# Macaron stages: scores and P*V in bursts of eight heads, one norm chain, one reversed-half rotary product, and a new order of all parts

### What is the reference?

```python
def local_attention(q, k, v):                # 16 heads of 64, windows of 32
    ...
    sim = jnp.einsum('bhwie,bhwje->bhwij', bq, bk2) * QK_SCALE
    sim = jnp.where(mask, -jnp.finfo(sim.dtype).max, sim)
    attn = jax.nn.softmax(sim, -1)
    out = jnp.einsum('bhwij,bhwje->bhwie', attn, bv2)

def attn_layer(x, Wqkv, qs, ksc, Wo):
    qkv = x @ Wqkv
    ...
    q = l2norm(q) * qs
    k = l2norm(k) * ksc
    ...
    q = q * cos * scale + rotate_half(q) * sin * scale
    k = k * cos * inv + rotate_half(k) * sin * inv
    out = local_attention(q, k, v)
    return out.transpose(0, 2, 1, 3).reshape(b, n, INNER) @ Wo

def ffn_layer(x, g, bln, W1, b1, W2, b2):
    xn = (x - mu) / jnp.sqrt(var + 1e-05) * g + bln
    a, gate = jnp.split(xn @ W1 + b1, 2, -1)
    return a * jax.nn.gelu(gate, approximate=False) @ W2 + b2

# _L0_ffn_ref: six layers, dimension 128
for i in range(DEPTH):
    x = attn_layer(shift_tokens(x), Wqkv[i], q_scale[i], k_scale[i], Wo[i]) + x
    x = ffn_layer(shift_tokens(x), ln_g[i], ln_b[i], W1[i], b1[i], W2[i], b2[i]) + x

# the whole, x of 4 x 512 x 128
x = x + 0.5 * _L0_ffn_ref(_layernorm(x, axis=-1), ...)
x = x + _L0_attn_ref(_layernorm(x, axis=-1), ...)      # ALiBi attention, 16 heads of 8
x = x + 0.5 * _L0_ffn_ref(_layernorm(x, axis=-1), ...)
```

### What does the change do?

In the table of slots one start per step takes the place of the fixed period, and all slots are new. The score matmuls of a step are issued in two bursts of eight heads (before: eight units of two heads), each over both score banks, with the two heads of a pair on the two halves of the rows in turn; P*V comes in two bursts of eight heads (before: four of four), and the transposed probabilities have four buffers instead of two. In the four-tile phase Q's and K's norms of all heads go through one chain; the three-tile phase keeps two. The rotary product with the swapped halves is one DVE operation over a reversed view instead of two. Both copies of V run on DVE (before: one on ACT). The cast of the next layer's weights and the normalisation of the feed-forward part move from DVE to GpSimd. The reciprocals come in two groups of eight heads instead of four of four. The diff is cut to these parts; the slots are shown in part.

```diff
@@ -118,162 +118,153 @@
 PIPELINE = {
-    TPS: (21.19, {
-        ("in", 0): {"PE": 51.56, "ACT": 61.78, "DVE": 0.00},
-        ("qkv", 0): {"PE": 54.59, "ACT": 66.36},
...
-        ("s", 0): {"PE": 74.22, "DVE": 25.69},
-        ("exp", 0): {"ACT": 91.13},
-        ("s", 1): {"PE": 74.91, "DVE": 25.69},
-        ("exp", 1): {"ACT": 91.42},
-        ("rden", 0): {"DVE": 27.19},
-        ("nrm", 0): {"POOL": 107.92},
...
+    TPS: ([0.0000, 16.8736, 33.9433, 50.9987, 67.9880, 85.0633, 102.0026, 119.1030, 136.1116, 153.1867, 170.2600,
+         187.3745, 204.4540, 221.5540, 238.4787, 255.5816, 272.6513, 289.6555, 306.5920, 323.6608, 340.7878,
+         357.8399, 374.8075, 392.0775], {
+        ("in", 0): {"PE": 0.0000, "ACT": 4.8150, "DVE": 1.4649},
+        ("qkv", 0): {"PE": 0.9274, "ACT": 6.9601},
...
+        ("norm", 0): {"DVE": 13.7947, "ACT": 20.3252},
+        ("newton", 0): {"DVE": 18.5599},
+        ("kn", 0): {"POOL": 22.5631},
...
+        ("s", 0): {"PE": 25.7473, "DVE": 27.9676},
+        ("exp", 0): {"ACT": 35.6812},
+        ("s", 1): {"PE": 34.7488, "DVE": 28.6603},
+        ("exp", 1): {"ACT": 39.9148},
+        ("rden", 0): {"DVE": 36.8992},
+        ("nrm", 0): {"POOL": 42.2704},
...
+        ("split", 0): {"POOL": 20.3526},
+        ("tables", 0): {"POOL": 20.2112},
...
+    WT: ([0.0000, 18.4773, 36.9547, 55.4320, 73.9093, 92.3182, 110.8640, 129.3413, 147.8187, 166.2933, 184.7733,
+         203.2507, 221.7280, 240.2053, 258.6827, 277.1600, 295.6373, 313.9853], {
+        ("in", 0): {"PE": 0.5769, "ACT": 0.3933, "DVE": 0.0000},
...
-    period, parts = PIPELINE[tiles]
-    at = [(slots[engine] + period * g, part, k, g) for (part, k), slots in parts.items() if engine in slots
+    starts, parts = PIPELINE[tiles]
+    at = [(slots[engine] + starts[g], part, k, g) for (part, k), slots in parts.items() if engine in slots
           for g in range(tiles * DEPTH)]
...
-    return [4 * (u // 2) + u % 2, 4 * (u // 2) + u % 2 + 2]
+    return [2 * u, 2 * u + 1]
@@ -338,8 +329,12 @@
...
     SLOTS_O = 2
-    SLOTS_F = 2 if T == TPS else 3
+    SLOTS_F = 2
     KT_SLOTS = 3
+    SU = PAIRS // 2
+    SLOTS_P = 4
+    NORMS = 1 if T == TPS else 2
+    NH = 2 // NORMS
     with ExitStack() as ctx:
@@ -423,12 +418,15 @@
...
         N_TA, N_TP, N_F = 4, GROUPS, 5
-        N_O, N_OF = GROUPS + 1, 3
+        N_PV, N_O, N_OF = 2, 3, 3
         SHIFT, XNT, GATE, LIN, OUT = range(N_F)
...
             return ap.rearrange("p (h d) -> p h d", d=DH)
+
+        def halves(ap):
+            return ap.rearrange("p (h s d) -> p h s d", s=2, d=DH // 2)
@@ -549,19 +547,22 @@
...
                 elif part == "kn":
-                    pool.wait_ge(norm_ready, 2 * g + k + 1)
+                    pool.wait_ge(norm_ready, NORMS * g + (k + 1 if NORMS == 2 else 1))
                     pool.wait_ge(rot_ready, 4 * g + 2 * k + 1)
...
                 elif part == "nrm":
-                    pool.wait_ge(rden_ready, GROUPS * g + k + 1)
+                    pool.wait_ge(rden_ready, 2 * g + k // 2 + 1)
                     group = pr[:, 4 * k:4 * k + 4, :]
...
                 elif part == "split" and l < SPLITS:
+                    cols = slice(t * WSTAGE, (t + 1) * WSTAGE)
+                    pool.wait_ge(w_staged[g % 2], 16 * (g // 2 + 1))
+                    need(pool, qkv_ps, 6 * T * l)
+                    nc.gpsimd.tensor_copy(w_high[:, (l + 1) % 2, cols], wstage[:, g % 2, :]).then_inc(w_high_ready, 1)
                     pool.wait_ge(w_high_ready, g + 1)
-                    cols = slice(t * WSTAGE, (t + 1) * WSTAGE)
                     nc.gpsimd.tensor_tensor(w_low[:, (l + 1) % 2, cols], wstage[:, g % 2, :],
...
                 elif part == "tables" and l < DEPTH - 1:
@@ -580,6 +581,9 @@
...
                     nc.gpsimd.tensor_tensor(frstd[:], fve[:], minus_half[:], ALU.pow).then_inc(frstd_ready, 1)
+                    pool.wait_ge(frstd_ready, g + 1)
+                    nc.gpsimd.tensor_scalar(hs[:, g % 2, :], hs[:, g % 2, :], fmv[:, 0:1], frstd[:, 0:1],
+                                            ALU.subtract, ALU.mult).then_inc(xn_ready, 1)
             if pads:
@@ -606,22 +610,18 @@
...
                                          ACT.Copy).then_inc(xs_high_ready, 1)
-                elif part == "qkv" and k < 4:
+                elif part == "qkv":
                     if first and g == 0:
...
                     nc.scalar.activation(sq[:, k % 2, :], QKV[(k + 1) % 2][:, :], ACT.Square).then_inc(sq_ready, 1)
-                elif part == "qkv" and k == 4:
-                    act.wait_ge(qkv_ps, 6 * g + k + 1)
-                    if g >= 2:
-                        act.wait_ge(v_moved[g % 2], moved(g - 2))
-                    nc.scalar.activation(v[:, g % 2, 0:8, :], heads8(QKV[1][:, :]), ACT.Copy).then_inc(v_ready[0], 1)
                 elif part == "norm":
-                    act.wait_ge(ssm_ready, 2 * g + k + 1)
-                    nc.scalar.activation(ln_ss[:, k, :], ssm[:, k, :], ACT.Ln).then_inc(ln_ss_ready, 1)
-                    act.wait_ge(ln_ss_ready, 2 * g + k + 1)
-                    nc.scalar.activation(root[:, k, :], ln_ss[:, k, :], ACT.Exp, scale=-0.5).then_inc(root_ready, 1)
+                    n, at = slice(NH * k, NH * k + NH), NORMS * g + k + 1
+                    act.wait_ge(ssm_ready, at)
+                    nc.scalar.activation(ln_ss[:, n, :], ssm[:, n, :], ACT.Ln).then_inc(ln_ss_ready, 1)
+                    act.wait_ge(ln_ss_ready, at)
+                    nc.scalar.activation(root[:, n, :], ln_ss[:, n, :], ACT.Exp, scale=-0.5).then_inc(root_ready, 1)
                 elif part == "rot":
@@ -641,10 +641,11 @@
...
                 elif part == "pt":
                     act.wait_ge(tp_ps, N_TP * g + k + 1)
-                    need(act, o_ps, N_O * g + k - 1 if k >= 2 else N_O * (g - 1) + GROUPS - 1 + k)
-                    nc.scalar.activation(prT[0:KEYS, k % 2, :, :], blocks4(TP[0:KEYS, :]), ACT.Copy).then_inc(tp_free, 1)
+                    need(act, o_ps, N_O * (g - 1) + k // 2 + 1 if SLOTS_P == 4 else N_O * g + 1 if k >= 2 else
+                         N_O * (g - 1) + 2)
+                    nc.scalar.activation(prT[0:KEYS, k % SLOTS_P, :, :], blocks4(TP[0:KEYS, :]), ACT.Copy).then_inc(tp_free, 1)
                 elif part == "ot":
-                    act.wait_ge(o_ps, N_O * g + 2 * k + 2)
+                    act.wait_ge(o_ps, N_O * g + k + 1)
                     nc.scalar.activation(oT[:, 4 * k:4 * k + 4, :], blocks4(O[:, :]), ACT.Copy).then_inc(o_free, 1)
@@ -706,55 +707,51 @@
...
                     need(dve, rot_ready, n - 1)
-                    for a, b in ((0, DH // 2), (DH // 2, 0)):
-                        sn = tabs[:, l % 2, t, 2 * (c // 2) + 1, a:a + DH // 2].unsqueeze(1).broadcast_to([P, 8, DH // 2])
-                        last = nc.vector.tensor_tensor(heads8(swap[:, k % 2, :])[:, :, a:a + DH // 2],
-                                                       src[:, :, b:b + DH // 2], sn, ALU.mult)
-                    last.then_inc(w_ready, 1)
+                    sn = tabs[:, l % 2, t, 2 * (c // 2) + 1, :].rearrange("p (s d) -> p s d", s=2).unsqueeze(1).broadcast_to(
+                        [P, 8, 2, DH // 2])
+                    nc.vector.tensor_tensor(halves(swap[:, k % 2, :]), halves(bank[:, :])[:, :, ::-1, :], sn,
+                                            ALU.mult).then_inc(w_ready, 1)
                 elif part == "qkv":
...
                         dve.wait_ge(v_moved[g % 2], moved(g - 2))
-                    nc.vector.tensor_copy(v[:, g % 2, 8:16, :], heads8(QKV[0][:, :])).then_inc(v_ready[1], 1)
+                    n = slice(8 * (k - 4), 8 * (k - 3))
+                    nc.vector.tensor_copy(v[:, g % 2, n, :], heads8(QKV[(k + 1) % 2][:, :])).then_inc(v_ready[k - 4], 1)
                 elif part == "squares":
...
                 elif part == "norm":
-                    dve.wait_ge(ss_ready, 4 * g + 2 * k + 2)
-                    nc.vector.tensor_scalar(ssm[:, k, :], ss[:, k, :], SQ_UP, 1e-24 * SQ_UP, ALU.mult,
+                    n = slice(NH * k, NH * k + NH)
+                    dve.wait_ge(ss_ready, 4 * g + 2 * NH * (k + 1))
+                    nc.vector.tensor_scalar(ssm[:, n, :], ss[:, n, :], SQ_UP, 1e-24 * SQ_UP, ALU.mult,
                                             ALU.max).then_inc(ssm_ready, 1)
...
                 elif part == "s":
-                    dve.wait_ge(s_ps, PAIRS * g + k + 1)
-                    if k % (PAIRS // 2) == 0:
-                        dve.wait_ge(norm_ready, 2 * g + k // 4 + 1)
+                    dve.wait_ge(s_ps, 2 * g + k // SU + 1)
+                    if k % SU == 0:
+                        dve.wait_ge(norm_ready, NORMS * g + (k // SU + 1 if NORMS == 2 else 1))
                     need(dve, tp_ps, N_TP * (g - 1) + k // 2 + 1)
-                    for hh, hd in enumerate(unit_heads(k)):
+                    for e, hd in enumerate(unit_heads(k)):
```

(87 more changed lines are left out.)

122 lines of the change are left out of this document (114 added, 8 removed).

### Where does the old version spend its time?

The page is one execution under the profiler, slowest core; times in us unless marked ns, Lnnn a source line. Parts: engine busy times, 40 slices in busy tenths (PEclk is TensorE's granted clock), DMA queues, the critical chain, the costliest instruction groups (busy, mean ns, idle before and its releaser), DMA issues. The chain is left out here.

```text
span 981.7 us, 29037 instructions; the slowest of 8 cores (972.8 to 981.7 us)
## 1 busy us (share of the span) xinstructions
PE 888.8 (91%) x9821; PEld 703.4 (72%) x9821; DVE 865.8 (88%) x3361; ACT 819.5 (83%) x2553; POOL 623.9 (64%) x742
## 2 busy tenths in 40 slices
PE   1699999999999999999778956899999999999995
PEld 1478878878877887887645634677787778777874
DVE  4999999999999999999448857799999999999972
ACT  2589999999999999999736844589989998999983
POOL 3677777777777777776320006577777778776650
PEclk9899999999999999999967986799999999999996
DMA  8432133233234224112000006412434125221210
GB/s 198 99 93 51 50 93 95 51 93 95 51 91 97 51 81 107 50 51 68 10 17 1 2 17 175 109 51 55 111 93 101 51 64 141 55 55 37 58 31 6
DMA packets 52685, 68.87 MB, mean 70 GB/s; under 512 B 16829, under 2 KB 37178, under 8 KB 52538
## 3 DMA queue, kind: packets, MB, share of 16 engines
q1 hardware_dynamic: 52538, 67.01, 27.1%
HBM read 35.34 MB, written 0.20 MB: 36 GB/s over the span
## 5 line engine op out<-in xcount | busy, mean ns | idle before, releaser
L639 ACT ACTIVATE f_pr<-f_pr,f_mn 128x96 f32<-128x96 f32 x672 | 242.9, 366 | 1.7 <-DVE f_mn L744 0.6
L550 POOL TENSOR_TENSOR f_qk<-f_qk,f_swap 128x512 f32<-128x512 f32 x168 | 220.8, 1320 | 28.5 <-DVE f_swap L711 27.9
L560 POOL TENSOR_TENSOR f_pr<-f_pr,f_rden 128x384 f32<-128x384 f32 x168 | 138.7, 826 | 101.2 <-DVE f_rden L755 100.8
L744 DVE CUSTOM_DVE_ANT_0 f_pr<-f_psS,mask,f_norms 128x96 f32<-128x96 f32 x672 | 177.2, 308 | 9.3 <-PE f_psS L844 8.0
L824 PE MATMUL f_psQ<-w_high,f_xs_high 128*128 128x512 f32 x252 | 126.0, 500 | 31.2 <-DVE f_xs_low L690 14.8
L844 PE MATMUL f_psS<-f_kT,f_qT 64*64 64x96 f32 x2688 | 141.8, 256 | 1.9 <-DVE f_mn L744 1.8
L639 ACT ACTIVATION_READ_ACCUMULATOR f_pr<-f_pr,f_mn 128x1 f32 x672 | 128.8, 192 | 0.0
L844 PEld LDWEIGHTS f_psS<-f_kT,f_qT 64*64 64x64 f32 x2688 | 94.2, 132 | 46.8 <-issue 23.4
L711 DVE TENSOR_TENSOR f_swap<-f_psQ,f_tabs 128x256 f32<-128x256 f32 x336 | 124.5, 410 | 0.0
L865 PEld LDWEIGHTS f_psO<-f_prT,f_v_half 96*64 96x64 f32 x2688 | 91.1, 139 | 36.9 <-issue 25.6
L614 ACT ACTIVATE f_sq<-f_psQ 128x512 f32<-128x512 f32 x168 | 99.8, 594 | 21.2 <-PE f_psQ L824 16.0
(11 more groups left out here) (132 smaller groups left out, 1843.1 us busy)
## 6 DMA issues: line engine op xcount, KB each, us to landing
f_v_half<-f_v SPq DMA_DIRECT2D x42, 384.0 KB, 5.2
f_v_half<-f_v SPq DMA_DIRECT2D x42, 256.0 KB, 3.7
f_wstage<-in_L_ffn_Wqkv SPq DMA_DIRECT2D x24, 384.0 KB, 5.6
f_wstage<-in_L_ffn_Wqkv SPq DMA_DIRECT2D x15, 512.0 KB, 6.7
f_wo<-in_L_ffn_Wo SPq DMA_DIRECT2D x12, 512.0 KB, 5.7
f_w<-in_L_ffn_W SPq DMA_DIRECT2D x12, 341.0 KB
f_v_half<-f_v SPq DMA_DIRECT2D x30, 128.0 KB, 3.2
f_qk<-in_L_ffn_Wqkv SPq DMA_DIRECT2D x6, 256.0 KB, 8.8
```

The costliest lines, as they stand in the source:

```text
L550: nc.gpsimd.tensor_tensor(chunk, chunk, swap[:, k % 2, :], ALU.add).then_inc(rot_ready, 1)
L560: nc.gpsimd.tensor_tensor(group, group, rden[:, 4 * k:4 * k + 4].unsqueeze(2).broadcast_to([P, 4, KEYS]), ALU.mult).then_inc(p_ready, 1)
L639: last = nc.scalar.activation(pr[:, hd, :], pr[:, hd, :], ACT.Exp, scale=-1.0, bias=mn[:, hd:hd + 1], accum_out=row_sum[:, hd:hd + 1])
L744: last = nc.vector.tensor_tensor_reduce(pr[:, hd, :], S[k % 2][:, hh * KEYS:(hh + 1) * KEYS], const["mask"][:, int(t == 0), :], norms[:, t ...
```

### How long did it take before?

| what | value |
|---|---|
| three runs of the kernel before | 983.02, 1061.90 and 1075.51 us |
| the profiled execution: time / span on the device | 983.48 / 981.7 us |
| spans of the eight cores | 972.8 to 981.7 us |
| busy over the whole span: PE, DVE, ACT, POOL | 91%, 88%, 83%, 64% |
| chain that ended last, by engine | PE 29%, ACT 5%, SyncE's queue 3%, DVE 2% |
| DVE normalisation of the layer norm (L777), mean of one | 531 ns |
| DVE small operations of a norm chain, means (L725, L730, L733, L736) | 355, 375, 190, 175 ns |
| ACT Ln and Exp of a norm chain, means (L622, L624) | 210, 216 ns |
| DVE reciprocal of four heads (L755), mean of one | 167 ns |

### Faster or slower?

Faster: a run takes 1.1% less time than it did.

In the runs taken together with those of the kernel before, the changed kernel took 971.2 to 975.3 us where the kernel before took 983.0 and 987.8 us: a ratio of 0.9887, with a 95% interval of 0.9852 to 0.9922. The change makes the kernel 1.1% faster. (Runs in which the cores of one die took longer at a lower granted clock are left out of every ratio and every time given here; of the runs of the kernel before, those of 1061.9 and 1075.5 us are such.) The profiled execution has a span of 973.5 us on its slowest core, core 7, against 981.7 us.

A forecast was written before the change was run, and what follows sets the result against it. PE, DVE and ACT, all nearly full, were taken to bound the Macaron phases together. Savings of 24 x 1.8 + 18 x 1.2 = 65 us in tiles and 8 us in fills and drains took 983 to 910 us, range 865 to 960.

The forecast's parts named there:

- PE's saving: TensorE in both Macaron phases: score records in bursts on alternating row halves and fewer tile-shape changes save 1 to 1.5 us of 18.7.
- ACT's 1.0 us: ScalarE, per four-tile-phase tile: losing a V copy (0.58 us) and one Ln and Exp pair (0.43 us) leaves about 17.0 of 18.0 us.
- GpSimd's 16 us: GpSimd, per tile: taking over the cast and the normalisation raises its busy time from 14.0 to near 16 us.
- DVE's term: DVE, per tile: pays 0.68 us for V, loses cast, normalisation, one small-operation chain and more, from 18.3 to about 16.5 us.
- One norm chain instead of two: DVE, four-tile phase: dropping one chain of small operations saves some 1.1 us a tile, 0.38 us for its first operation.
- The step that failed: Macaron phases: shortening all three full engines shortens the tile time, to 17.6 us (four-tile phase) and 18.6 us (three-tile phase).
- The base: Macaron phases before the change: a tile takes 19.4 us, and 19.8 us in the later stretch, from counts of TensorE records.
- The fills and drains: At the two fills and drains: the new order follows a tile over a shorter distance, worth perhaps 8 us.
- The rival: Bursts needing everything at once stall PE 2.4 us more per tile, giving 1,010 us; chance 0.06 for slower by over 2%.

### Why was the prediction wrong?

The time fell, as forecast, but by 1.1% and not by 7.4% (983 to 910 us), and it lies outside the range.

**What the parts cost.** Most of this was right. PE's saving was forecast as 1 to 1.5 us a tile and was 1.3 us in the four-tile phase and 1.8 us in the three-tile phase; ACT's 1.0 us was 0.9 us; GpSimd's 16 us were 15.7 us. DVE's term was mis-sized: forecast from 18.3 to 16.5 us (its listed items add up to 2.1 us and would give 16.2 us), measured from 18.5 to 17.7 us in the four-tile phase and from 18.9 to 18.6 us in the three-tile phase. One norm chain instead of two was to save half of the chain's time. But the four operations over both halves took 483, 526, 457 and 192 ns, where those over one half had taken 355, 375, 190 and 175 ns: 1.66 us a tile instead of 2.19 us. The minima of the four over both halves lie at 310, 174, 191 and 191 ns; the rest is read as waiting for GpSimd (last section), and it did not halve with them. In the three-tile phase, which keeps two chains, they got longer: 1.33 us a tile before, 2.66 us after (640 to 960 us), mostly in the last operation (175 to 660 ns). The normalisation that left DVE there had taken 1.20 us, more than twice the 0.53 us of the four-tile phase, by waiting in the same way.

**The step that failed.** The forecast took the busy time of the busiest engine, near 17.6 us, as the new step. That is where the gain went: with the busiest engine busy for 17.7 us the step was 18.30 us in the four-tile phase, and with 18.6 us it was 19.55 us in the three-tile phase. The step is read as a closed loop through engines that each work in a fixed order: output product, DVE's sum and statistics, GpSimd's root and normalisation, PE's feed-forward transpose with what stands behind it, ACT, DVE's rotary products, the copy of the output. Before the change PE was idle for 1% of the time, so PE's own work filled the step, and how long the loop was then is not known. The change took 1.3 to 1.8 us off PE, and in the three-tile phase 1.4 us of it came back as PE's wait for the normalised tile. Three runs speak for such a loop and against the throughput of DVE or PE. With the copies of V on DVE cut to an eighth, DVE had 0.5 us (four tiles) and 1.0 us (three tiles) less to do per tile, and the steps stayed at 18.27 and 19.54 us (18.30 and 19.55 us with the change). With PE's score products 0.7 to 0.8 us slower per tile, the four-tile step grew by 0.05 us and the three-tile step by 0.37 us. With GpSimd's normalisation of 0.81 us left out, on an engine idle for 14% of the time, the steps fell by 0.49 and 0.52 us and the kernel to 950 us. That last cut also took 0.4 and 0.5 us a tile off DVE, whose small operations wait for GpSimd, so the share of the loop in it is argued from the run with the narrow copies and not measured by itself. No run relieved ScalarE alone, and in the four-tile phase the path of the loop was not seen in a trace. The share of busy time (91%, 88%, 83%) said that little room was left; it did not say which order of waits would remain when the room grew.

**The base.** A step before was read as 19.4 and 19.8 us, from counts of records in stretches that held the fill. It was 18.77 and 19.66 us. (By the same count of 217 records a tile the later stretch gives 19.6 us; the 19.8 us was a slip.) Of the forecast 1.8 us a step in the four-tile phase, 0.6 us was this error alone.

**The fills and drains.** A shorter path of a tile through the order was to give 8 us at the fills and drains. The two fills gave 12.1 us (8.2 and 3.9 us), but the drains took 14.5 us more (10.2 and 4.3 us), so this term was +2.4 us. In part that is PE's wait for the tile that GpSimd now normalises, which grew by 2.1 us in the first drain and by 3.2 us in the second; with the normalisation left out, the drains were 2.4 and 5.6 us shorter. With the last tile's P*V shifted ahead of the feed-forward matmuls of the tile before, the first drain became 5.9 us longer, and the second did not change beyond what the cores differ by. What else lengthened the first drain is not settled.

**The other side.** The rival, that bursts make PE stall 2.4 us a tile more, named the right kind of effect at too large a size: PE's idle time grew by 0.8 us (four tiles) and 1.6 us (three tiles), and it waited for the normalised tile, for h and for DVE's rotary products, hardly for the bursts' own inputs.

So the main cause of the small gain: the change took 0.8 to 1.3 us a tile off the three full engines in the four-tile phase and 1.8 us off PE in the three-tile phase, but the step fell only from 18.77 to 18.30 us and from 19.66 to 19.55 us, because a chain of waits through DVE, GpSimd, PE and ACT, longer than any engine's own work, now sets it (1.4 us a step of PE's wait for GpSimd's tile in the three-tile phase); and of the 23.0 us won in fills and steps the drains took 14.5 us back.

### What carries over to other kernels?

When several engines are all over 90% busy in a fixed order, work taken off them becomes gain only as far as the loop of waits behind them is shorter; follow the chain of waits through one whole step and add it up before subtracting work from the busiest engine. A chain of small operations that crosses engines (statistics, root, normalisation, transpose) is the first place to look, even where the engine that holds it is the idlest. And read the length of a step from the starts of one instruction that occurs once per step, and price the fill and the drain by themselves: a new order can win in one and lose in the other.
